# The narrow step of a two-sided adjacency product as one run ahead of the wide step, with later loads held behind it and the last stores on ScalarE's queue

## The diff under test

The four banks of the narrow sums are declared as one tensor `rest_sum` of four banks. `both_steps` is gone: the narrow step of panel p-1 runs as one block of 128 matmuls and then the wide step. The loads of tiles 16 to 39 of panel p (2 to 8) wait for the narrow step of panel p-1 beside the wide step of p-2. The last two stores are issued by ScalarE instead of SyncE. The last adds, two times four of 128x128, are two of 128x512 over all four banks.

```diff
--- before.py
+++ after.py
@@ -89,9 +89,10 @@
         fin_square = work[:, 0, 0:TAIL + 1, :]
         fin_z = work[:, 0, 8:8 + TAIL + 1, :]
 
-        v_sum = [bank(f"v_sum{b}") for b in range(2)]
+        rest_sum = ctx.enter_context(nc.psum_tensor("rest_sum", [P, G, 512], F32))
+        v_sum = [rest_sum[:, b, :] for b in range(2)]
         h_sum = [bank(f"h_sum{g}") for g in range(G)]
-        spare = [bank(f"spare{b}") for b in range(2)]
+        spare = [rest_sum[:, 2 + b, :] for b in range(2)]
 
 
 
@@ -157,6 +158,7 @@
         wide_taken = sem("wide_taken")
         narrow_taken = sem("narrow_taken")
         h_taken = sem("h_taken")
+        last_taken = sem("last_taken")
         fin_flipped = sem("fin_flipped")
         fin_squared = sem("fin_squared")
         fin_var = sem("fin_var")
@@ -232,10 +234,14 @@
                 load_x(c)
             for u in range(PAIRS):
                 load_first(u)
             for p in range(1, PANELS):
                 for k in range(GROUPS):
                     if p >= 2:
-                        sp.wait_ge(wide_done if k < 2 * WIDE // LOAD else narrow_done, p - 1)
+                        sp.wait_ge(wide_done, p - 1)
+                        if LOAD * k >= 2 * WIDE_AT:
+                            sp.wait_ge(narrow_done, p if p < PANELS - 1 else p - 1)
                     load(p, k)
 
             for m in range(TAIL):
@@ -243,11 +249,6 @@
                 for h in range(2):
                     first = group_tile(m, h)
                     sp.dma_start(tiles_of(out_users, out_items, first, 4), xr[:, first:first + 4, :]).then_inc(stored, 16)
-            for half in range(2):
-                first = 2 * WIDE + NARROW // 2 * half
-                sp.wait_ge(last_ready, NARROW // 2 * half + NARROW // 2)
-                sp.dma_start(tiles_of(out_users, out_items, first, NARROW // 2),
-                             xr[:, first:first + NARROW // 2, :]).then_inc(stored, 16)
             sp.wait_ge(stored, 16 * (2 * TAIL + 2))
 
         @block.gpsimd
@@ -445,6 +446,11 @@
                 part = slice(NARROW // 2 * half, NARROW // 2 * half + NARROW // 2)
                 nc.scalar.activation(fin[:, 1, TAIL, part], fin[:, 0, TAIL, part], ACT.Sqrt, bias=eps[:],
                                      scale=1.0 / D).then_inc(fin_std, 1)
+            for half in range(2):
+                first = 2 * WIDE + NARROW // 2 * half
+                act.wait_ge(last_ready, NARROW // 2 * half + NARROW // 2)
+                act.dma_start(tiles_of(out_users, out_items, first, NARROW // 2),
+                              xr[:, first:first + NARROW // 2, :]).then_inc(stored, 16)
 
         @block.vector
         def _(dve):
@@ -591,13 +597,13 @@
                     sums = banks[g][:, 0:count * SQ].rearrange("p (t r) -> p t r", r=SQ)
                     nc.vector.tensor_tensor(rows, sums, rows, ALU.add).then_inc(h_taken, 1)
 
+
             def take_last(half):
                 dve.wait_ge(last_done, 3)
-                for g in range(G):
-                    rows = h_acc[:, WIDE + NARROW // 2 * half:WIDE + NARROW // 2 * half + NARROW // 2, g, :]
-                    sums = early[g][:, NARROW // 2 * SQ * half:NARROW // 2 * SQ * half + NARROW // 2 * SQ]
-                    nc.vector.tensor_tensor(rows, sums.rearrange("p (t r) -> p t r", r=SQ), rows,
-                                            ALU.add).then_inc(h_taken, 1)
+                first, end = NARROW // 2 * half, NARROW // 2 * half + NARROW // 2
+                rows = h_acc[:, WIDE + first:WIDE + end, :, :].rearrange("p t g r -> p g t r")
+                sums = rest_sum[:, :, SQ * first:SQ * end].rearrange("p g (t r) -> p g t r", r=SQ)
+                nc.vector.tensor_tensor(rows, sums, rows, ALU.add).then_inc(last_taken, 1)
 
             def fin_sum(m, squares):
                 dve.wait_ge(fin_squared, squares)
@@ -755,14 +761,15 @@
 
             def narrow_step(p):
                 pe.wait_ge(pair_turned, PAIRS * p + PAIRS)
+                at_least(pe, v_pooled, G * p)
+                at_least(pe, v_ready, 2 * p)
                 for k in range(BLOCKS // 2):
                     for g in range(G):
                         last = narrow_sums(p, g, k)
                 last.then_inc(narrow_done, 1)
 
-
-            def both_steps(p):
-                pe.wait_ge(pair_turned, PAIRS * p + PAIRS)
+            def wide_step(p):
+                pe.wait_ge(pair_turned, PAIRS * p + WIDE)
                 pe.wait_ge(v_pooled, G * p)
                 pe.wait_ge(v_ready, 2 * p)
                 if p == 1:
@@ -770,20 +777,6 @@
                 for j in range(BLOCKS):
                     for g in range(G):
                         last = wide_sums(p, g, j, j == 0, j == BLOCKS - 1)
-                    if j < BLOCKS // 2:
-                        for g in range(G):
-                            rest = narrow_sums(p, g, j)
-                    if j == BLOCKS // 2 - 1:
-                        rest.then_inc(narrow_done, 1)
-                last.then_inc(wide_done, 1)
-
-            def wide_step(p):
-                pe.wait_ge(pair_turned, PAIRS * p + WIDE)
-                pe.wait_ge(v_pooled, G * p)
-                pe.wait_ge(v_ready, 2 * p)
-                for j in range(BLOCKS):
-                    for g in range(G):
-                        last = wide_sums(p, g, j, False, j == BLOCKS - 1)
                 last.then_inc(wide_done, 1)
 
 
@@ -841,9 +834,8 @@
             for p in range(2, PANELS):
                 add_pairs(p, 0, WIDE_AT, WIDE_AT)
                 if p < last_p:
-                    both_steps(p - 1)
-                else:
-                    wide_step(p - 1)
+                    narrow_step(p - 1)
+                wide_step(p - 1)
                 add_pairs(p, WIDE_AT, PAIRS, WIDE_AT)
             pe.wait_ge(wide_taken, 2 * G)
             narrow_step(last_p - 1)
@@ -875,7 +867,7 @@
             rest_step(early, range(4, BLOCKS // 2)).then_inc(last_done, 1)
             pe.wait_ge(gamma_ready, 1)
             for half in range(2):
-                pe.wait_ge(h_taken, G * (2 + half + 1))
+                pe.wait_ge(last_taken, half + 1)
                 for k in range(NARROW // 2):
                     last = nc.tensor.matmul(last_bank[half][:, P * k:P * k + P],
                                             h_acc[:, WIDE + NARROW // 2 * half + k].rearrange("p g r -> p (g r)"),
```

## The program it belongs to

```python
N_USERS, N_ITEMS, EMB = 2048, 3072, 64            # N = 5120, all float32
def gnn(h, adj, W_u, diag_u, par_u, W_i, diag_i, par_i, ln_gamma, ln_beta):
    u = par_u[0] * par_u[1] * (diag_u[:, None] * h[:2048] @ W_u) + h[:2048]
    i = par_i[0] * par_i[1] * (diag_i[:, None] * h[2048:] @ W_i) + h[2048:]
    e = jnp.concatenate([u, i], axis=0)            # 5120 x 64
    h2 = adj @ (adj.T @ e)                         # adj is 5120 x 5120
    mu, var = jnp.mean(h2, -1, keepdims=True), jnp.var(h2, -1, keepdims=True)
    return (h2 - mu) * jax.lax.rsqrt(var + 1e-5) * ln_gamma + ln_beta + h
def reference(x, adj, ...):
    h = jnp.maximum(_layernorm(x, axis=-1), 0.0)
    return x + gnn(h, adj, ...)
```

## Baseline

| | us |
|---|---|
| time, median of 3 runs (lowest to highest) | 388.26 (387.39 to 388.52) |
| the profiled execution: time / span | 387.14 / 385.2 |
| PE busy / DVE busy in the span | 369.2 (96%) / 288.3 (75%) |
| chain of waits: PE / DVE | 92% / 6% |
| one load of four tiles (1 MB), issue to landing: shortest / median | 5.0 / 14.4 |
| one store of 128 KB, issue to landing, median | 1.8 |
| one add of a 128x512 PSUM tile to `h_acc` (line 512) | 0.683 |
| the four adds of `take_last(0)` (line 599) in the chain | 0.80 |
| bytes that the instruction queues q8 and q14 moved, of 108.39 MB | 0.79 MB |

### Its profile

How to read it: one execution, slowest core, us unless ns; L and a number is a source line. 1 busy time by engine, 2 the same in 40 slices (tenths; PEclk the granted TensorE clock), 3 DMA queues, 4 the chain that set the end, 5 groups by cost and what they waited for, 6 DMA issues and landing times.

```text
span 385.2 us, 12478 instructions
## 1 busy us (share of the span) xinstructions
PE 369.2 (96%) x5794; PEld 231.1 (60%) x5794; DVE 288.3 (75%) x347; ACT 65.4 (17%) x161; POOL 54.7 (14%) x86
## 2 busy tenths in 40 slices
PE   4997999999999999999999999999999999999992
PEld 4763566654565666666565664665465556456981
DVE  6999969993698199639926981896399369859756
ACT  5510400220050005002200500050013005002121
POOL 4756700100010001001000100010010001001055
PEclk9999999999999999999999999999999999999999
DMA  7999999992699399939956992899299669920012
GB/s 244 390 386 380 386 386 387 387 388 98 210 392 386 111 375 386 331 131 388 386 194 223 387 387 101 326 386 375 88 392 388 235 240 387 385 87 2 5 57 83
DMA packets 55747, 108.39 MB, mean 281 GB/s; under 512 B 2544, under 2 KB 3824, under 8 KB 55696
## 3 DMA queue, kind: packets, MB, share of 16 engines
q1 hardware_dynamic: 55120, 107.49, 76.4%
q10 hardware_dynamic: 448, 0.05, 0.1%
q0 software_dynamic: 128, 0.07, 0.1%
HBM read 106.29 MB, written 1.31 MB: 279 GB/s over the span
## 4 chain that ended last, share of the span: by engine, by line
PE 92%; DVE 6%; DMA 1%; ACT 0%; issue 0%; DVEq 0%
PE v_sum L702 43%; PE h_sum L733 33%; PE v_sum L751 5%; DVE work L486 4%; PE h_sum L751 2%; PE h_sum L798 2%; PE h_sum L679 2%; PE v_sum L798 2%; PE spare L751 1%; DMA xr<-x_dram 1%; PE v_sum L809 0%; DVE xr L650 0%; DVE h_acc L455 0%; DVE stat L453 0%; DVE fin L604 0%; PE spare L668 0%
## 5 line engine op out<-in xcount | busy, mean ns | idle before, releaser
L486 DVE STREAM_TRANSPOSE work<-work 128x1024 f32<-128x1024 f32 x200 | 227.5, 1204 | 43.2 <-PE v_sum L702 43.2
L702 PE MATMUL v_sum<-work,e 128*64 128x256 f32 x1600 | 177.1, 380 | 2.1 <-DMA work<-adj_dram 2.1
L702 PEld LDWEIGHTS v_sum<-work,e 128*64 128x64 f32 x1600 | 113.2, 137 | 67.6 <-issue 9.1
L733 PE MATMUL h_sum<-work,v_rep 32*64 32x512 f32 x2304 | 141.8, 589 | 1.0 <-DVE work L486 0.6
L733 PEld LDWEIGHTS h_sum<-work,v_rep 32*64 32x64 f32 x2304 | 62.2, 132 | 41.2 <-issue 29.3
L410 ACT COPY v_rep<-v_t 32x256 f32<-32x256 f32 x68 | 27.4, 403 | 184.9 <-DVE v_t L500 152.7
L318 POOL COPY v_rep<-v_t 32x256 f32<-32x256 f32 x36 | 14.4, 400 | 295.6 <-DVE v_t L500 265.7
L751 PE MATMUL spare<-work,v_rep 32*64 32x256 f32 x448 | 37.4, 374 | 0.0
L751 PE MATMUL v_sum<-work,v_rep 32*64 32x256 f32 x448 | 34.3, 374 | 0.0
L751 PEld LDWEIGHTS v_sum<-work,v_rep 32*64 32x64 f32 x448 | 17.1, 132 | 24.9 <-issue 24.0
L525 DVE TENSOR_TENSOR h_acc<-v_sum,h_acc 128x256 f32<-128x256 f32 x14 | 5.3, 419 | 25.8 <-PE spare L751 25.8
(11 more groups left out here) (101 smaller groups left out, 168.4 us busy)
## 6 DMA issues: line engine op xcount, KB each, us to landing
work<-adj_dram SPq DMA_DIRECT2D x90, 1024.0 KB, 14.4
work<-adj_dram SPq DMA_DIRECT2D x20, 512.0 KB, 11.3
xr<-x_dram SPq DMA_DIRECT2D x5, 256.0 KB, 5.2
out_dram<-xr SPq DMA_DIRECT2D x10, 128.0 KB, 1.8
gamma<-L_gnn_ln_gamma_dram POOLq DMA_DIRECT2D x1, 32.0 KB, 5.4
beta<-L_gnn_ln_beta_dram POOLq DMA_DIRECT2D x1, 32.0 KB, 5.5
w_two<-L_gnn_W_u_dram ACTq DMA_DIRECT2D x1, 16.0 KB, 3.5
par_row<-L_gnn_par_u_dram POOLq DMA_DIRECT2D x1, 0.0 KB, 4.3
```

The source lines that it names most:

```text
L486: nc.vector.transpose(pair, pair).then_inc(pair_turned, 1)
L702: last = nc.tensor.matmul(part[D * h:D * h + D], e[:, t, :], work[:, p % 2, t, W // 2 * h:W // 2 * h + W // 2], start=t in (0, 2 * split), ...
L733: last = nc.tensor.matmul(h_sum[g][D * h:D * h + D, 0:WIDE * SQ].rearrange("d (b t r) -> d b t r", b=2, r=SQ), block_of(p, g, j), wide_row ...
```

## Expected

The prediction took TensorE to bound the kernel. Gains of 1.8 (slow panels), 0.85 (last stores) and 0.1 (adds) summed to 2.75 us off 388.26, giving 385.5 us, range 383.6 to 388.6.

## Timing with the edit

Run time went up by 2.8%.

The changed kernel takes 398.16 us (median of 4 runs, 397.06 to 399.03), the kernel before 387.82 us (386.65 to 388.52) beside it: a ratio of 1.0275, 95% interval 1.0245 to 1.0306. It is slower by 10.3 us. The span of the profiled execution grew from 385.2 to 395.2 us.

What follows compares the result with a forecast made beforehand.

Steps and rivals of the forecast that it cites:

- the margin of the held loads: Ten loads in a row: tile 15 of the next panel lands 29.5 us after the narrow run, needed at 29.6; slower 0.14.
- The size of a miss: Held loads only slightly slower would stall each of seven panels by some 0.5 us, making the time 390.8 us.
- The slips of the slow panels: Two panels, later part of the interleaved products: instructions late behind loads; 1.8 of 2.4 us excess expected to go.
- The sum over TensorE: Splitting the steps removes no TensorE work: narrow 3.64 us and wide 13.92 make 17.56, what the interleaved pair takes.
- The end: After the last rows: stores from ScalarE save 0.85 us, two adds of about 0.68 for eight small ones 0.1.

## Review

### Why the prediction was wrong

**The outcome and its cause.** The prediction was 385.5 us, a gain of 2.75 us; the changed kernel took 398.16 us against 387.82, 10.3 us more. The main cause is the hold on the loads, which closes a cycle longer than TensorE's work: the last six of a panel's ten loads go out only at the end of the narrow run of the panel before, the first four loads of the next panel queue behind them, TensorE cannot start the next narrow run without the fourth, and the next hold ends only with that run. The cycle is 31.17 us (ten loads of four tiles, 1 MB each) + 1.95 (two pairs of tiles) + 3.64 (narrow run) = 36.76 us against 34.79 us of work; the panels of the changed kernel measured 36.7 us. Seven panels lose 13.6 us. With the hold taken back and all else kept the kernel took 389.41 us; with five loads held instead of six, 383.13 us, all of the loss gone. In that run the ninth load, which TensorE then needs, landed 28.3 to 29.2 us after the narrow run, just in time in each panel. With the hold alone put on the interleaved kernel, where the narrow products end 6.9 us later in the step, a panel took 43.9 us on average and the kernel 447.38, in a single run.

**The step that failed: the margin of the held loads.** The prediction named this path as the strongest way to be slower, but set the tenth landing at 29.5 us after the narrow run (27.2 us of bytes and 2.3 us to start) and the need for it at 29.6, so it took the loads to be in time and gave 0.14 to a slower kernel. TensorE could go on only at 31.17 us. The bytes were right: ten loads at 385 GB/s are 27.2 us. The fixed part was 4.0 us, not 2.3: 2.4 us until the queue was at speed, and the rest at the end, where the last 2.5 us moved at 211 and 49 GB/s. The 2.3 us is what the shortest landing of a single load gives (5.0 us less 2.7 us of bytes); ten loads in a row take more to start and to end than that one did. Even the first of the ten landed 5.6 to 5.8 us after the narrow run in the seven panels, not 5.0. The Trainium skill, "DMA: Bandwidth & Descriptors", section "Anatomy of one DMA — SWDGE (gpsimd) path", gives a fixed cost of about 2.0 us for one transfer that GpSimd issues, mostly at its completion. These loads are issued by SyncE and ten stand in a row; this case's figure for them is 4.0 us, and the measurement decides.

The need was mis-sized too, by less: the next narrow run starts 1.95 us after TensorE goes on, where two pairs in the flow of a panel take 1.74, so TensorE had to be able to go on within 34.79 - 1.95 - 3.64 = 29.2 us. By this even the predicted 29.5 would have been late by 0.3 us in each panel. A margin of 0.1 us between two sums of some 29.5 us each was no margin.

**The size of a miss.** The prediction priced a miss at 0.5 us in each of seven panels, 3.5 us in all, and put the time at 390.8 us. Taken from its own 385.5 us that would be 389.0; 390.8 comes out only if the gain on the slips below is dropped too, which it did not say. That it would repeat in each was right: a late load delays the narrow run, which delays the next held loads. It measured 1.94 us a panel (36.73 us on average against 34.79), and the next round has no slack in which to recover it.

**The slips of the slow panels: the gain came, the cause is an inference.** A slip is time that TensorE loses inside a step while it waits for no load or engine. The prediction read the 2.4 us that two panels of the kernel before lost as instructions of TensorE arriving late behind the loads, and expected 1.8 us of them back; all slips of that kernel's seven panels are 3.0 us, and all of them went. Its evidence, loads at 386 GB/s beside the step, did not single out the slow panels: the window it took is of a panel of 34.80 us, four of the six panels whose step meets loads at 386 to 388 GB/s in its first 10 us lost at most 0.2 us, and the longest stop in a slow one, 0.33 us at 199.10 us, fell after the loads had ended (0 GB/s from 199 to 200 us). In the changed kernel and with five loads held, where the queue is idle during the narrow run, no step slips: seven steps of 17.37 us each with five held. With the hold taken back five of seven steps slip, 6.4 us in all. One packet of 16 KB of the queue that fetches instructions starts 2.3 to 2.7 us later there in each step. In the longest case such a packet ran from 227.1 to 228.2 us, TensorE stood still from 228.72 to 229.69, and then went on; in another it ran from 192.1 to 193.3, and TensorE stood from 193.89 to 194.60. The slow panels of the kernel before show the same order: a packet from 197.1 to 198.2, a stop from 199.10 to 199.43. In all seven such stops of three traces TensorE goes on 1.2 to 1.6 us after the end of a packet. That TensorE waited for just these packets is an inference from the order; what a packet holds is not in the trace. The Trainium skill, "Runtime: NRT & Kernel Launch", section "Instruction fetch mechanics", says that a sequencer fetches the next block of 16 KiB, 256 instructions, on a DMA queue of its own while it works on the present one. The trace agrees on the block (45 packets, 0.74 MB, for 11,588 matmuls and weight loads). The section calls the cost of a block's boundary mostly hidden. If the slips are such a cost, it was hidden in all seven steps whose narrow run met an idle load queue, and in two of seven where it met a full one.

**What the prediction overlooked there:** the dense run alone, without the hold, is a loss. The kernel before with only the new stores and last adds took 386.75 us; with the narrow run in one piece added it took 389.41, 2.7 us more. 256 matmuls and weight loads pass in 3.64 us in the narrow run, against 13.7 us for 512 in the wide one; that a late packet is felt sooner for this reason is an argument, not a measurement.

**The sum over TensorE: right.** The narrow and the wide run together take 17.37 to 17.46 us and the interleaved pair 17.4 to 17.6 us where it does not slip.

**The end: right in kind, too large by 0.25 us.** The prediction had 0.95 us for the last stores on ScalarE's queue and the two large adds. They gave 0.7 us in the traces and 0.67 us with that part alone (ratio 0.9982, 95% interval 0.9968 to 0.9995). After the last row is ready the span lasted 2.6 us, not 3.1: a gain of 0.5 us for the stores, where 0.85 was expected. ScalarE had issued its second store 0.42 us after the last row, close to the predicted 0.5; but the last store to be issued was now one of the group before, on SyncE, 0.6 us after the last row, and from there to the last landing it took 1.6 us where it had taken 1.4. The remaining 0.2 us are the adds: 0.61 us of them stand in the chain of waits, where the four small ones had 0.80 and 0.1 was expected. The two adds take 0.68 us each, as the prediction had it.

**The account.** Seven panels at 1.94 us more: +13.6. Slips of the kernel before that are gone: -3.0 (its seven panels took 327.8 - 81.3 = 246.5 us, seven of 34.79 are 243.5). The end: -0.7. Together +9.9 us; the spans differ by 10.0, and the measured times by 10.3.

### What to carry to other kernels

When a load is made to wait for a step, close the cycle before judging it: from the releasing instruction through every load that stands in the queue, to the work that needs the last of them, back to the releasing instruction, and compare with the engine's own period; a shortage is paid in every round, and one transfer fewer behind the wait may remove it all, as it did here. For the time of several loads in a row take the landing of the last of such a row from a trace, not the shortest landing plus bytes. In this kernel a short stretch dense in matmuls lost nothing where the load queue was idle and 6.4 us in seven steps where it was full; where the loads have the slack for it, the idle queue is worth trying.

### What the runs showed of the hardware

- The tenth of ten loads of 1 MB in a row landed 30.9 to 31.3 us after the event that released the first, in seven panels of the changed kernel, and 31.1 to 32.2 us in seven with the hold alone: 27.2 us of bytes at 385 GB/s and some 4 us besides.
- TensorE lost up to 2.0 us in a step of 17.37 us with no wait that the profile names, when 128 matmuls of 32x256 in 3.64 us ran beside loads at 385 to 388 GB/s; the same run at 5 GB/s lost nothing in seven steps, though the wide run behind it had loads beside it at 324 to 337 GB/s.
- In the seven stops over 0.1 us that the chains of waits show inside such steps, in three traces, TensorE went on 1.2 to 1.6 us after a packet of 16 KB of the instruction queue had ended.
